# Causal mask of the row-maximum blocks: a VectorE addition into SBUF in place of a TensorE product in PSUM

**Profile.** The page is one execution under the profiler, slowest core; times in us unless marked ns, Lnnn a source line. Parts: engine busy times, 40 slices in busy tenths (PEclk is TensorE's granted clock), DMA queues, the critical chain, the costliest instruction groups (busy, mean ns, idle before and its releaser), DMA issues.

```text
span 2510.4 us, 48100 instructions
## 1 busy us (share of the span) xinstructions
PE 2315.0 (92%) x20326; PEld 1281.5 (51%) x20416; DVE 1335.7 (53%) x2050; ACT 856.1 (34%) x1379; POOL 667.3 (27%) x489
## 2 busy tenths in 40 slices
PE   6599969999999996989399999999999999999998
PEld 3255537777777773444144444444444544444443
DVE  5444347666767650566566666666666669200010
ACT  3211105777777773233233333333333322100000
POOL 1433231222322221333333333333333300100000
PEclk9799988999999998999699999999999999999999
DMA  4231131221122101222313322322232177813010
GB/s 168 85 114 52 60 82 71 51 53 45 36 53 53 44 21 42 78 84 76 84 51 84 76 75 60 85 76 64 71 85 63 50 208 145 269 46 124 34 34 34
DMA packets 118198, 193.58 MB, mean 77 GB/s; under 512 B 16160, under 2 KB 83488, under 8 KB 115072
## 3 DMA queue, kind: packets, MB, share of 16 engines
q1 hardware_dynamic: 117984, 190.50, 26.8%
HBM read 139.86 MB, written 50.07 MB: 76 GB/s over the span
## 4 chain that ended last, share of the span: by engine, by line
PE 45%; DVE 2%; DMA 2%; SPq 1%; issue 1%; ACT 0%; POOL 0%; DVEq 0%
PE d_ps L1222 32%; PE d_ps L1248 14%; DMA d_side<-h_rows 1%; DVE d_side L1471 1%; SPq L1143 1%; DVE region L1482 1%; DMA d_side<-in_down_sz 1%; DMA d_side<-in_gu_sz 0%; SPq L1127 0%; DVE d_side L1461 0%; DVE d_side L1459 0%; POOL d_side L1605 0%; DVE d_side L1409 0%; DVE d_side L1476 0%; SPq L1110 0%
## 5 line engine op out<-in xcount | busy, mean ns | idle before, releaser
L1222 PE MATMUL d_ps<-region,d_side 128*128 128x512 f16 (+1 forms) x3696 | 799.4, 380 | 30.4 <-DVE d_side L1409 30.4
L1222 PEld LDWEIGHTS d_ps<-region,d_side 128*128 128x128 f16 (+1 forms) x3696 | 370.4, 100 | 459.4 <-DVE d_side L1409 30.8
L1248 PE MATMUL d_ps<-region,d_side 128*128 128x512 f16 (+1 forms) x2112 | 459.1, 381 | 4.2 <-DVE region L1482 3.3
L754 DVE TENSOR_REDUCE b_mpart<-b_m 128x4 f32<-128x512 f32 x576 | 357.3, 684 | 176.3 <-PE b_m L644 176.2
L700 ACT ACTIVATE region<-b_st,k_score 128x512 f32<-128x512 f32 x576 | 349.6, 697 | 87.5 <-PE b_st L631 86.7
L1248 PEld LDWEIGHTS d_ps<-region,d_side 128*128 128x128 f16 (+1 forms) x2112 | 207.1, 98 | 256.0 <-issue 4.9
L644 PE MATMUL b_m<-b_kst,b_qst 96*128 96x128 f16 x2304 | 230.6, 226 | 30.4 <-DMA b_kst<-k_rows 20.7
L662 PE MATMUL b_av<-region,held 128*32 128x128 f32 x4608 | 233.7, 275 | 0.0
L662 PE MATMUL b_av<-region,b_ones 128*32 128x128 f32 x4608 | 231.4, 273 | 0.0
L631 PE MATMUL b_st<-b_qst,b_kst 98*128 98x512 f16 x576 | 219.3, 385 | 5.6 <-ACT region L700 5.4
L644 PEld LDWEIGHTS b_m<-b_kst,b_qst 96*128 96x128 f16 x2304 | 175.0, 101 | 85.0 <-DVE b_mpart L754 16.9
(11 more groups left out here) (146 smaller groups left out, 2064.9 us busy)
## 6 DMA issues: line engine op xcount, KB each, us to landing
d_side<-in_gu_sz SPq DMA_DIRECT2D x80, 256.0 KB, 6.8
h_rows<-d_side SPq DMA_DIRECT2D x60, 256.0 KB, 2.5
d_side<-h_rows SPq DMA_DIRECT2D x6, 2304.0 KB, 16.0
b_qst<-q_rows SPq DMA_DIRECT2D x48, 256.0 KB, 4.5
d_side<-in_gu_q SPq DMA_DIRECT2D x20, 512.0 KB, 5.7
a_xin<-in_x SPq DMA_DIRECT2D x16, 512.0 KB, 6.0
q_rows<-a_rhl SPq DMA_DIRECT2D x64, 128.0 KB
region<-den_rows SPq DMA_DIRECT2D x64, 128.0 KB, 2.7
```

The source lines that it names most:

```text
L754: nc.vector.tensor_reduce(mpart[:, :, l, s - base(l)], M[G % M_RING][:].rearrange("p (h c) -> p h c", h=GQ), AX.X, ALU.max).then_inc(m_red, 1)
L1222: last = nc.tensor.matmul(bank(e, j)[0:w, :], wc[c % 2][:, j, a, k, 0:w], K.X[:, 4 * b:4 * b + 4, FACTOR[j], x, k, :], start=(j in OPENS a ...
L1248: last = nc.tensor.matmul(D[i % 4][:, h * 512:(h + 1) * 512], hs[i // 4 % 2][0:w, c, a, cols], wd[0:w, c, b, h * 512:(h + 1) * 512], start ...
```

**Old kernel.**

| | us |
|---|---|
| time, median of 3 (lowest, highest) | 2511.36 (2509.28, 2511.62) |
| the profiled execution's own time | 2512.18 |
| its span in the trace | 2510.4 |
| attention stage in the trace | about 364 to 930 |
| TensorE matmul busy over the span | 2315.0 (92%) |
| VectorE busy over the span | 1335.7 (53%) |
| ScalarE busy over the span | 856.1 (34%) |
| GpSimd busy over the span | 667.3 (27%) |

**Reference program.**

```python
scores = jnp.einsum('bhgtd,bhkd->bhgtk', qg, k) / math.sqrt(DH)
causal = jnp.tril(jnp.ones((t, t), dtype=bool))
scores = jnp.where(causal[None, None, None], scores, jnp.finfo(jnp.float32).min)
attn = jax.nn.softmax(scores, axis=-1)
ctx = jnp.einsum('bhgtk,bhkd->bhgtd', attn, v)
```

**Modification.** In the diagonal blocks of the row-maximum scores TensorE no longer writes the mask; the four score products each start their own part of the buffer. VectorE waits until its reduction before is complete, adds PSUM buffer and mask into one SBUF buffer (128 x 512, float32), waits for that addition to complete, and reduces the SBUF buffer. The PSUM buffer is still released by the reduction (`m_red`). The exponentials' mask on GpSimd is untouched.

```diff
+        masked = sb("masked", [P, QW], F32)
+        m_masked = sem("m_masked")
@@ scores_for_max
                 wait(pe, m_red, G - M_RING + 1)
-                diagonal = s == base(l)
-                if diagonal:
-                    nc.tensor.matmul(M[G % M_RING][:], K.identb[:], K.maskb[:], start=True, stop=False,
-                                     skip_group_check=True)
                 for h in range(GQ):
                     last = nc.tensor.matmul(M[G % M_RING][:, h * P:(h + 1) * P], qst[0:96, u % 3, h, l * P:(l + 1) * P],
                                             kst[0:96, u % 3, kt * P:(kt + 1) * P],
-                                            start=not diagonal, stop=True, skip_group_check=True)
+                                            start=True, stop=True)
                 last.then_inc(m_mm, 1)
@@ block_max
                 if s == 0:
                     wait(dve, m_all, u)
-                nc.vector.tensor_reduce(mpart[:, :, l, s - base(l)], M[G % M_RING][:].rearrange("p (h c) -> p h c", h=GQ),
+                src = M[G % M_RING]
+                if s == base(l):
+                    wait(dve, m_red, G)
+                    nc.vector.tensor_tensor(masked[:], src[:], K.maskb[:], ALU.add).then_inc(m_masked, 1)
+                    dve.wait_ge(m_masked, u * UT + l + 1)
+                    src = masked
+                nc.vector.tensor_reduce(mpart[:, :, l, s - base(l)], src[:].rearrange("p (h c) -> p h c", h=GQ),
                                         AX.X, ALU.max).then_inc(m_red, 1)
```

**Forecast.** It took TensorE as busy nearly throughout the attention stage, but waiting for VectorE's reductions in bursts. 15 units at 4.1 us give 62, the first unit about 6: 68, of which 63 kept; 2574 us, range 2545 to 2592.

**After the run.** New time over old: 1.0394, so slower.

| | before | after |
|---|---|---|
| time, median (lowest, highest), us | 2510.91 (2509.28, 2511.62) | 2609.60 (2609.08, 2609.90) |
| span of the profiled execution, us | 2510.4 | 2607.5 |

The ratio is 1.0394, 95% interval 1.0376 to 1.0412: 98.7 us slower. The forecast was 2574 us, and its range ended at 2592 us.

A forecast was written before the change was run, and what follows sets the result against it.

The forecast's parts named there:

- The mechanism of the waits: Attention-stage bursts: the sixth block needs the third reduction, and the unit-end transpose waits for VectorE; together 4.1 us per unit.
- the burst at the unit's end: Sixth burst of a unit (blocks 33 to 35, then 0 to 2), two diagonals and the unit maximum: plus 1.6 us.
- the five bursts of a unit that have a diagonal block first or second: Each starts its sixth block 0.4 to 0.6 us later, net of the removed matmul: 2.5 us per unit.
- priced a diagonal block at 0.8 us: VectorE, each diagonal block: a 683 ns addition plus two self-waits that end the overlap of reductions, about 0.8 us.
- the removed product: TensorE's mask matmul on a diagonal block, 0.22 us each, netted against the sixth block's later start in five bursts.
- 4.1: Added us per unit in the attention stage: 2.5 from five bursts plus 1.6 from the sixth; 15 units give 62 us.
- The first unit's maxima: First unit, whose maxima are VectorE's alone (36 reductions in 21.99 us): about 6 us more.
- The 5 us that were taken off: Allowance on the whole sum: of 68 us the forecast kept 63, since waits may overlap.
- The 105 us for 128 additions: VectorE, all diagonal blocks: 128 additions at about 0.8 us each, some 105 us.
- the sum: Attention-stage waits: 62 us for 15 units plus about 6 for the first, 68 us, of which 63 kept.
- the full 28 us: TensorE: 128 removed mask matmuls, each holding it 0.22 us, 28 us in all.
- its other side: VectorE's idle time absorbs the additions and TensorE keeps its 28 us: 2483 us; chance of any faster result 0.04.

**Why the change cost 99 us, and why the forecast held only 63 of them.**

**Main cause: TensorE waits for VectorE, about 80 of the 99 us (77 of 97 in the traces).** The row-maximum blocks go through three PSUM buffers, and VectorE's reductions, about 0.6 us apart, were already the slower side of each burst of six blocks: TensorE issues a pair of scores and row-maximum scores every 0.44 us. An addition of 691 ns on a diagonal block comes on top, in program order. Two other effects, told below, were then taken away: nine idle products filled TensorE's new pause at the unit's end, and a VectorE operation that collided with GpSimd was moved. The kernel still took 2594.10 us against 2509.99 us, 84 us more, of which the idle products are 2. In its trace a unit took 40.79 to 40.84 us against 35.98 us before, in each of 13 like units: 4.83 us each, 63 us. The first units and the last, which differ, bring some 14 us more in the changed kernel; how much of this belongs to a slow clock that lasts longer at the start of the stage (until 410.6 in place of 399.5 us) is not separated.

**The mechanism of the waits was forecast rightly.** The forecast said that VectorE's additions lie on TensorE's path, since the sixth block of a burst waits for the third reduction and the transposed maxima wait for blocks 0 to 2. Putting the mask of blocks 0 and 1 back on TensorE shortened the unit by 1.66 us (forecast: 1.6 us for the burst at the unit's end), and the kernel took 2574 us; doing only those two on VectorE lengthened it by 1.66 us, to 37.64 us, and the kernel took 2545.59 us.

**Terms of the waits were mis-sized.** The forecast put plus 0.4 to 0.6 us on each of the five bursts of a unit that have a diagonal block first or second. Bursts whose second block is diagonal (two of them) took 0.86 us more (3.85 against 2.99 us, from the burst's first weight load to the first of the value products behind it). The forecast priced a diagonal block at 0.8 us; there it delays the reductions by 0.93 us, since the wait for the reduction ahead of the addition also takes the overlap away, 0.80 us between starts in place of 0.60 us. It also credited the removed product against that; but TensorE was waiting there anyhow. Bursts with the diagonal first cost 0.45 to 0.51 us, within the forecast. With the 1.66 us at the unit's end this makes 4.83 us per unit and not 4.1, 9.5 us over the 13 like units. The first unit's maxima were put at 6 us and took 8.4 us more, counted from VectorE's first work of the stage, which happened to start 2.8 us earlier. The 5 us that were taken off "since waits may overlap" had no row behind them, and no such gain appeared in the like units. (The 105 us for 128 additions at 0.8 us should be 102; nothing rests on it.)

**The step that failed: the sum ends with the waits, and nothing was put down for what they and the shifted work set off, 21 us in the 13 like units: falls of the clock, and a collision of VectorE with GpSimd.** Before, the clock stood at 1.00 from 400 us to the end of the attention stage. Nearly every unit now had a pause of 2.26 us on TensorE at its end. Behind it, in 11 of 13 units, TensorE was granted 1.2 in place of 2.4 GHz for 3.5 to 7 us while it was busy:

```profile
646.00:649.50 3.50, 3.50 (x42) 2.66 (x46) 3.50 (x3) 2.64 (x4) 2.22 (x2) 0.51 0.00 0
```

The last figures are the granted clock, 0.51, and the DMA's. With nine idle products put into the pause the clock stayed at 1.00. Its price is not half its length: units in which only the clock fell took 0.75 us (3.5 us low) to 2.6 us (7 us low) more. With only blocks 0 and 1 on VectorE, where TensorE hardly waits in the bursts behind, 3.5 us low cost 1.5 to 1.6 us; this fits that part of the low stretch here lies where TensorE waits for VectorE anyhow, which no run shows apart.

The other consequence was a collision. One VectorE operation on the output weights, in eight units, took 1.28 us before, though it overlapped a GpSimd subtraction that started 0.71 us behind it. In four of them the subtraction now started 0.01 us ahead, and VectorE's took 3.2 us. This does not come from the pause: the addition on block 3, which stands ahead of the operation in VectorE's order, delays it by 0.51 us from the transpose, and without block 3's product the subtraction starts 0.21 us sooner. With the mask of blocks 0 and 1 back on TensorE, and so no new pause, all eight took 3.2 us; with only those two on VectorE none did. Such units take 1.75 us more when the clock does not fall: with the pause filled all eight collided, and moving that operation alone brought 2609.15 us down to 2594.10 us.

In the changed kernel the eight units with a fall alone make 12.3 us of the 21, the one with a collision alone 1.75 us, and the three with both 6.7 us. In these the two hide each other in part (one with both took no longer than with the collision alone), so the clock has 14 to 18 us of the 21 and the collision the rest.

The page "TensorE: Matmul & The Clock Gate" of the Trainium skill, in "What's actually happening", says that the slow clock is the default and that activity releases it; the filled pause agrees. Its section "HAM oscillation — how this bites in real kernels" says that a loop that lets TensorE idle in each pass can pay for the transition each time; here 11 of 13 units did. The page "GPSIMD Engine Reference" of the Trainium skill, under "Specifications", says that GpSimd shares its SBUF interfaces with VectorE and contends with VectorE instructions that have two SBUF inputs. The slow operation is one of these, and 3.2 against 1.28 us agrees, though only where GpSimd's had started first; the mask addition, with one input in PSUM, took 691 ns throughout.

**The product that was removed was worth 12.6 us, not 28.** Without product and addition the kernel took 2498.89 us against 2511.51 us. The forecast had not counted the full 28 us but netted it inside the bursts; its other side, 2483 us with VectorE's idle time taking the additions, was out of reach even with no mask at all.

What stays open: why the clock falls behind some pauses of 2.26 us and not behind others. With only blocks 0 and 1 on VectorE it fell in about half of the units, with the same pause. Open too is how the clock's falls vary from one execution to the next: with the colliding operation moved and the pause not filled, four executions took 2605 to 2620 us.

**What to carry to other kernels.**

Before moving work to an engine that is "only 70% busy", find the place where the other engine waits for its result within a burst; here, with a buffer ring of three, each diagonal block on VectorE delayed TensorE by 0.45 to 0.86 us, and the average idle time bought little. Then go on past the first wait: ask whether a new pause on TensorE can let its clock fall, and which operations of VectorE and GpSimd run side by side and could change their order, and price those or widen the range for them. A product on TensorE that stands in front of such a wait is worth less than its time, here 12.6 of 28 us.

**What the runs showed of the hardware that was not expected.**

- The clock fell behind pauses of only 2.26 us (once of 1.28 us) between long busy stretches, for 3.5 or 7 us, and a filled pause prevented it altogether. It fell in 11 of 13 units in the changed kernel's trace and in all 13 in the one trace with the VectorE operation moved; whether the move did that, or one execution differs from another, is not shown.
- A VectorE operation with two SBUF inputs that started 0.01 us behind a GpSimd subtraction lasted 3.2 us in place of 1.28 us, a bit more than GpSimd's 2.13 us and most of its own. Where VectorE's started first, 0.27 us ahead, it took 1.28 us and GpSimd's 3.01 us: who starts first decides who pays.

```profile
689.54 1.28 DVE L792 SCALAR_TENSOR_TENSOR wos<-wos,sc 128x1024 f16<-128x1024 f32 x1
...
689.81 3.01 POOL L815 TENSOR_TENSOR region<-region 128x1024 f16<-128x1024 f32 x1 [1.17 <-ACT region L720]
```

- An operation with one SBUF input can be hit too. The scaling of the maxima at the unit's end (128 x 32, float32 to float16) takes 1.15 to 1.17 us in the 14 units in which GpSimd's multiplication (128 x 1024, float32) is already running, and 0.18 us in the two others, in both kernels. It stands in VectorE's chain at the unit's end, in front of the reductions that the transpose waits for.
- A wait on VectorE's own semaphore is not free here: the next operation starts 0.73 to 0.80 us after the one before in place of 0.60 us. The change from one operation to another does not do that by itself: without such a wait the output-weight operation starts 0.09 us before the reduction ahead of it ends (605.14 against 605.23 us). The page "VectorE: DVE Perf Modes" of the Trainium skill, in "The DRAIN you can't avoid", says that with eight tensor copies the semaphore after each cost nothing extra; for these operations of 512 columns the trace decides otherwise.
